# Eigenvalue counts by signs of leading minors, and leaf sweeps spread over more stages of VectorE

**Trace summary.** The page is one execution under the profiler, slowest core; times in us unless marked ns, Lnnn a source line. Parts: engine busy times, 40 slices in busy tenths (PEclk is TensorE's granted clock), DMA queues, the critical chain, the costliest instruction groups (busy, mean ns, idle before and its releaser), DMA issues.

```text
span 699.0 us, 13951 instructions; the slowest of 8 cores (696.5 to 699.0 us)
## 1 busy us (share of the span) xinstructions
PE 400.2 (57%) x2444; PEld 320.5 (46%) x2444; DVE 630.2 (90%) x4706; ACT 247.9 (35%) x965; POOL 283.0 (40%) x1166
## 2 busy tenths in 40 slices
PE   4999776766555443332235000003765599999995
PEld 3887665655444333221124000002643477777774
DVE  6778999999999999999997999999989588888883
ACT  1222211333333433333322122002993155455542
POOL 1665555666665555555530001000433044444441
PEclk9999999999999999999999999999995599999997
DMA  5000000000000000000000000000230012111221
GB/s 96 1 2 2 0 2 0 3 1 1 3 2 1 2 1 3 1 1 2 2 0 1 0 1 3 12 0 29 72 103 12 0 30 57 57 58 57 62 72 38
DMA packets 9404, 13.87 MB, mean 20 GB/s; under 512 B 2666, under 2 KB 3298, under 8 KB 9315
## 3 DMA queue, kind: packets, MB, share of 16 engines
q1 hardware_dynamic: 9315, 12.97, 6.8%
HBM read 9.03 MB, written 3.93 MB: 19 GB/s over the span
## 4 chain that ended last, share of the span: by engine, by line
DVE 64%; PE 26%; issue 6%; ACT 2%; POOL 1%; DMA 1%; POOLq 0%; DVEq 0%; SPq 0%; ACTq 0%
PE bank L2342 10%; DVE yv L1180 3%; DVE bank L1171 2%; DVE F L1213 2%; DVE Qs L567 2%; DVE Qs L572 2%; DVE rq L558 2%; DVE bank L1164 2%; DVE bank L1201 2%; PE bank L2407 2%; DVE rq L564 2%; DVE q L1218 2%; DVE qg L1232 2%; DVE lf L951 2%; PE bank L2173 2%
## 5 line engine op out<-in xcount | busy, mean ns | idle before, releaser
L2198 PE MATMUL bank<-F,yv 119*119 119x2 f32 (+58 forms) x236 | 42.8, 250 | 103.9 <-DVE yv L1180 102.2
L1805 ACT ACTIVATE sq<-bank 119x1 f32<-119x1 f32 (+58 forms) x118 | 19.5, 165 | 228.6 <-PE bank L2190 228.6
L2198 PEld LDWEIGHTS bank<-F,yv 119*119 119x119 f32 (+58 forms) x236 | 32.6, 192 | 125.0 <-DVE yv L1180 125.0
L2173 PE MATMUL bank<-C,F 118*118 118x118 f32 (+58 forms) x236 | 53.4, 322 | 40.3 <-DVE F L1208 39.7
L2097 POOL TENSOR_TENSOR prn<-pr,rsum 128x512 f32<-128x512 f32 x32 | 33.2, 1057 | 55.8 <-DVE rsum L1715 55.8
L2173 PEld LDWEIGHTS bank<-C,F 118*118 118x118 f32 (+58 forms) x236 | 32.2, 191 | 50.0 <-DVE F L1208 48.6
L2181 PE MATMUL bank<-C,F 118*118 118x118 f32 (+58 forms) x236 | 51.4, 313 | 0.0
L2004 POOL TENSOR_TENSOR colp<-LQ,RPS 118x1 f32<-118x1 f32 (+58 forms) x117 | 21.9, 187 | 71.7 <-ACT RPS L1767 71.6
L2194 PE MATMUL bank<-F,LQ 119*119 119x1 f32 (+58 forms) x236 | 40.5, 240 | 0.0
L2211 PE MATMUL bank<-C,cols 118*118 118x1 f32 (+58 forms) x234 | 40.3, 240 | 0.1
L1775 ACT ACTIVATE RXS<-bank,qg 118x118 f32<-118x118 f32 (+58 forms) x118 | 35.5, 301 | 12.5 <-DVE qg L1232 11.4
(11 more groups left out here) (572 smaller groups left out, 1718.0 us busy)
## 6 DMA issues: line engine op xcount, KB each, us to landing
xin<-in_x_dram SPq DMA_DIRECT2D x16, 240.0 KB, 3.0
xres<-in_x_dram SPq DMA_DIRECT2D x16, 240.0 KB, 3.0
out_dram<-res SPq DMA_DIRECT2D x16, 240.0 KB, 2.6
w_sb<-in_L_gnn_W_dram SPq DMA_DIRECT2D x2, 256.0 KB
C<-consts_dram SPq DMA_DIRECT2D x1, 326.0 KB, 4.2
gwb<-in_L_gnn_g_w_dram SPq DMA_DIRECT2D x1, 60.0 KB
thb<-in_L_gnn_th_w_dram SPq DMA_DIRECT2D x1, 60.0 KB
phb<-in_L_gnn_ph_w_dram SPq DMA_DIRECT2D x1, 60.0 KB
```

The lines of the kernel that those rows point to most:

```text
L2173: mm(bank[0][0:n, 0:n], spread(F[0:n, 3 * k + 4:3 * k + 5], n), ident[0:n, 0:n], start=True, stop=True).then_inc(s_row, 1)
L2198: mm(bank[4][0:m, k:k + 129:128], spread(yv[0:m, k:k + 1], m), F[0:m, 3 * k + 2:3 * k + 4], start=True, stop=True).then_inc(s_dy, 1)
```

**Starting point.**

| what | before |
|---|---|
| median of 3 runs | 701.38 us (701.04 to 701.53) |
| the profiled execution, its own time | 700.8 us |
| its span, slowest of 8 cores | 699.0 us |
| VectorE busy | 630.2 us (90%) |
| TensorE busy | 400.2 us (57%) |
| ScalarE busy, GpSimd busy | 247.9 us, 283.0 us |
| chain that ended last, VectorE / TensorE | 64% / 26% |
| VectorE busy, 384 to 420 us and 432 to 472 us | 36.00 of 36 us, 39.85 of 40 us |
| longest wait of VectorE, 360 to 565 us: L1021 for ScalarE L1791 | 4.3 us, once |
| first elimination, chain from L730 to L788 | 473.92 to 491.61 us: 17.7 us |
| second elimination, chain from L742 to L788 | 508.26 to 520.74 us: 12.5 us |

**Task.**

```python
h = jnp.maximum(_layernorm(x, axis=-1), 0.0)          # x: 128 x 120 x 512
# _L0_gnn_ref(h, adj, ...):
degv = A.sum(axis=0) + A.sum(axis=1) - jnp.diagonal(A)
dinv = degv ** (-0.5)
Ln = dinv[:, None] * (jnp.diag(degv) - A) * dinv[None, :]
_, U = jnp.linalg.eigh(Ln)                             # 120 x 120, signs of columns included
agg = jnp.einsum('vn,bvd->bnd', U, h)
out = jax.nn.relu(agg @ W1 + b1) @ W2 + b2
...                                                    # non-local block: theta, phi, g, softmax, batch norm
return x + jnp.einsum('nv,bvd->bnd', U, z) + z
```

**Change tried.** Counting in the call for the whole matrix (`call == 2`) goes by leading minors: two three-term recurrences, p_i = q_i p_(i-1) - e_i^2 p_(i-2), run from both ends in one instruction over [128, 2, tried]; every fifth step is divided by the minor before it. Negative signs are taken once, changes of sign between neighbours counted at the end. The late sweeps start with the turning of the matrix, which becomes a generator; the power series on ScalarE is cut into two factors behind each late sweep; and `leaf_signs` follows the sweeps in the bracketing.

```diff
-LATE_FROM = 52
+HALF_N = N // 2
+MINORS = 5
+COUPLED = 1e-13
...
+                if call == 2:
+                    ch.wait()
+                    ch.mark(TS(NC[:, 0, :], nE2[:, 0:HALF_N], -COUPLED, None, ALU.min))
+                    ch.mark(TS(NC[:, 1, 1:HALF_N], nE2[:, HALF_N + 1:N][:, ::-1], -COUPLED, None, ALU.min))
...
+                def minors(tried):
...
+                    for g, rows in ((0, a[:, 0:HALF_N]), (1, a[:, HALF_N:N][:, ::-1])):
+                        ch.mark(TT(Q[:, g], by_shift(rows, HALF_N, tried), by_row(sg[:, 0:tried], HALF_N, tried), ALU.subtract))
+                        yield
+                    ch.mark(dve.memset(flags[:, :, 0:tried], 0.0))
+                    for i in range(1, HALF_N):
+                        begins, after_begin, more = i % MINORS == 0, i % MINORS == 1, i + 1 < HALF_N
+                        ch.wait()
+                        ch.mark(TT(by_q, Q[:, :, i, :], Q[:, :, i - 1, :], ALU.mult))
+                        if begins:
+                            ch.mark(dve.reciprocal(over, Q[:, :, i - 1, :]))
+                        elif more:
+                            ch.mark(TT(by_e[(i + 1) % 2], Q[:, :, i - 1, :], coupling(i + 1), ALU.mult))
+                        yield
+                        ch.wait(back=1 if begins or more else 0)
+                        ch.mark(TT(Q[:, :, i, :], by_q, coupling(i) if after_begin else by_e[i % 2], ALU.add))
+                        if begins:
+                            ch.wait(back=1)
+                            ch.mark(TS(held, over, 1e30, -1e30, ALU.min, ALU.max))
+                            yield
+
+                            ch.wait()
+                            ch.mark(TT(Q[:, :, i, :], Q[:, :, i, :], held, ALU.mult))
+                        yield
...
+                    ch.mark(TS(here, flat, 0.0, None, ALU.is_lt))
...
+                    ch.mark(TT(middle_, middle_, last_, ALU.not_equal))
...
+                    ch.mark(TT(flat, here, ahead, ALU.not_equal))
...
+                    ch.mark(dve.tensor_reduce(cnt[:, 0:tried], shifted(Qs, N, tried).rearrange("p i k -> p k i"), AX, ALU.add))
...
+                counted_by = counts if call == 1 else minors
-                yield from counts(TRIED_FIRST)
+                yield from counted_by(TRIED_FIRST)
-                yield from counts(TRIED)
+                yield from counted_by(TRIED)
...
+            def matrix_turned():
...
             def late_sweeps():
 
-                for j in range(LATE_FROM):
-                    yield
                 for j in range((STEPS - SWEEP_AT) * SLOTS, SWEEPS * 2 * SLOTS):
...
-                yield
-                yield
-                yield
+                for _ in range(24):
+                    yield
...
-            run(bisect(ch, 2, N, a, e, an, bank[2][:, 0:1]), sweeps)
+            run(matrix_turned(), sweeps)
+            run(bisect(ch, 2, N, a, e, an, bank[2][:, 0:1]), itertools.chain(sweeps, signs))
...
-            for j in range(FACTORS):
+            def power(j):
...
             for s in range((STEPS - SWEEP_AT) // 2, SWEEPS):
                 leaf_sign(s)
                 leaf_root(s)
                 leaf_entries(s)
+                late = s - (STEPS - SWEEP_AT) // 2
+                for j in range(2 * late, min(2 * late + 2, FACTORS)):
+                    power(j)
+                if late == FACTORS // 2:
+                    act.wait_ge(s_pw, FACTORS + 3)
+                    act.activation(QT[0:N, :], bank[5][0:N, 0:N], ACT.Copy).then_inc(s_Q, 1)
```

More of the change, by code:

```diff
@@ L10 @@
 from contextlib import ExitStack
+import itertools
 import numpy as np
@@ L200, in gnn_block @@
         Qs = sb("Qs", P, N * TRIED_MOST)
+        FL = sb("FL", P, N // MINORS * (MINORS + 1) * TRIED_MOST)
+        NC = sb("NC", P, 2, HALF_N)
+        mt = sb("mt", P, 3, 2, TRIED_MOST)
+        mr = sb("mr", P, 2, 2, TRIED_MOST)
         Qu = sb("Qu", P, LEAF * TRIED_LAST)
@@ L589, in counts, with coupling @@
                     ch.wait()
+                def minors(tried):
+                    Q = Qs[:, 0:N * tried].rearrange("p (g i k) -> p g i k", g=2, k=tried)
+                    flat = Qs[:, 0:N * tried].rearrange("p (b r) -> p b r", b=N // MINORS)
+                    flags = FL[:, 0:N // MINORS * (MINORS + 1) * tried].rearrange("p (b r) -> p b r", b=N // MINORS)
+                    here, ahead = flags[:, :, tried:(MINORS + 1) * tried], flags[:, :, 0:MINORS * tried]
+                    by_q = mt[:, 0, :, 0:tried]
+                    by_e = mt[:, 1, :, 0:tried], mt[:, 2, :, 0:tried]
+                    over, held = mr[:, 0, :, 0:tried], mr[:, 1, :, 0:tried]
+                    both = mt[:, 1:3, 0, 0:tried]
+                    def coupling(i):
+                        return NC[:, :, i].unsqueeze(2).broadcast_to([P, 2, tried])
+                    for g, rows in ((0, a[:, 0:HALF_N]), (1, a[:, HALF_N:N][:, ::-1])):
[20 more added lines that the diff above has]
+                        yield
+                    ch.wait()
+                    ch.mark(TT(both, Q[:, 0, HALF_N - 2:HALF_N, :], Q[:, 1, HALF_N - 2:HALF_N, :], ALU.mult))
+                    yield
+                    ch.wait()
+                    ch.mark(STT(out=Q[:, 0, HALF_N - 1, :], in0=both[:, 0, :], scalar=nE2[:, HALF_N:HALF_N + 1],
+                                in1=both[:, 1, :], op0=ALU.mult, op1=ALU.add))
+                    yield
+                    ch.wait()
+                    ch.mark(TS(here, flat, 0.0, None, ALU.is_lt))
+                    yield
+                    middle_ = FL[:, (N // 2 // MINORS * (MINORS + 1) - 1) * tried:N // 2 // MINORS * (MINORS + 1) * tried]
+                    last_ = FL[:, (N // MINORS * (MINORS + 1) - 1) * tried:N // MINORS * (MINORS + 1) * tried]
+                    ch.wait()
+                    ch.mark(TT(middle_, middle_, last_, ALU.not_equal))
+                    yield
+                    ch.wait()
+                    ch.mark(TT(flat, here, ahead, ALU.not_equal))
+                    yield
+                    ch.wait()
+                    ch.mark(dve.tensor_reduce(cnt[:, 0:tried], shifted(Qs, N, tried).rearrange("p i k -> p k i"), AX, ALU.add))
+                    yield
+                    ch.wait()
@@ L1234, in _ @@
                 leaf_part(k, 11)
[L1236 to L1266, removed]
+            def matrix_turned():
+                ch.mark(dve.tensor_copy(TR[0:1, N + 1:N + 1 + STEPS], SG[0:1, :]))
+                yield
+                ch.mark(TT(TR[0:1, 1:1 + STEPS], SB[0:1, :], SB[0:1, :], ALU.mult))
+                ch.mark(dve.tensor_copy(TR[0:1, 2 * N - 1:2 * N], x_(STEPS, 1)))
+                yield
+                dve.wait_ge(s_A, STEPS)
+                ch.mark(dve.tensor_copy(TR[0:1, N - 1:N], A1[0:1, 0:1]))
+                dve.wait_ge(s_end, 1)
+                ch.mark(dve.tensor_copy(TR[0:1, 0:1], bank[3][0:1, 16:17]))
+                ch.wait(back=3)
+                ch.mark(TT(TR[0:1, 1:1 + STEPS], TR[0:1, 1:1 + STEPS], xy[0:1, :], ALU.mult))
+                yield
+                ch.wait()
+                TS(TR[0:1, 0:N], TR[0:1, 0:N], 1.0, None, ALU.add).then_inc(s_T, 1)
+                X = F[:, 3:3 + 3 * STEPS].rearrange("p (k g) -> p k g", g=3)[0:N, :, 0]
+                ch.mark(TT(V[0:N, :], X, SB[0:N, :], ALU.mult))
+                yield
+                ch.wait()
+                TT(V[0:N, :], ident[0:N, 1:N - 1][:, ::-1], V[0:N, :], ALU.subtract).then_inc(s_V, 1)
+                for _ in range(5):
+                    yield
+                dve.wait_ge(s_T, 2)
+                ch.mark(dve.tensor_copy(T[:, :], bank[3][:, 0:2 * N + 1]))
+                for _ in range(3):
+                    yield
+                VV = bank[2][0:STEPS, 0:STEPS]
+                dve.wait_ge(s_G, 1)
+                ch.mark(TT(VL[0:STEPS, :], VV, ident[0:STEPS, 0:STEPS], ALU.mult))
+                yield
+                ch.wait()
+                ch.mark(dve.tensor_reduce(dg[0:STEPS, 0:1], VL[0:STEPS, :], AX, ALU.add))
+                yield
+                ch.wait()
+                ch.mark(dve.reciprocal(dg[0:STEPS, 1:2], dg[0:STEPS, 0:1]))
+                yield
+                ch.wait()
+                ch.mark(TS(dg[0:STEPS, 2:3], dg[0:STEPS, 1:2], -2.0, None, ALU.mult))
+                yield
+                ch.wait()
+                STT(out=PW[0:STEPS, 0, :], in0=VV, scalar=dg[0:STEPS, 2:3], in1=above[0:STEPS, 0:STEPS],
+                    op0=ALU.mult, op1=ALU.mult).then_inc(s_L, 1)
@@ L1838, in _ @@
                                    scale=dg[0:STEPS, 2:3]).then_inc(s_pc, 1)
-            act.wait_ge(s_pw, FACTORS + 3)
-            act.activation(QT[0:N, :], bank[5][0:N, 0:N], ACT.Copy).then_inc(s_Q, 1)
             for s in range((STEPS - SWEEP_AT) // 2, SWEEPS):
```

**Estimate beforehand.** VectorE was taken to set the end through its two counting loops, the eliminations and the twisted solves. Terms -14 + 2 - 4 + 5 + 2.5 made -8.5 to -9 us, passed on in full: 692 us, range 684 to 699.

**Outcome.** The edit saved 1.6% of the run time.

The changed kernel takes 690.11 us (median of 4 runs, 689.72 to 690.61) against 701.39 us beside it, a ratio of 0.984 (95% interval 0.9823 to 0.9857). Its profiled execution spans 688.2 us on the slowest core.

A forecast was written before the change was run, and what follows sets the result against it.

The forecast's parts named there:

- the wait for ScalarE: VectorE's 4.3 us wait for ScalarE's power series, in the old first loop; forecast inside that loop's near 52 us.
- the first count: First counting loop on VectorE: near 52 us with its wait, 38 us by minors, so 14 us given back.
- the step of the elimination: Measure for a regular minors step: product, product, sum on the same 32 elements, 0.46 us; 0.57 us with two slots.
- My price of a slot: One sweep slot beside the counting loops adds about 0.06 us, from 0.21 us a pair against 0.15 us alone.
- The second count: Second counting loop: grows by 2 us, as it now carries the end of the sweeps and most of the signs.
- The passes over all minors: Two passes over all minors, comparison and small joins: add 2 us in the first and 3 us in the second loop.
- Turning, couplings and the short wait: Couplings, sweeps inside the turning and a short wait for ScalarE behind it: add 2 to 3 us.
- The signs: The elimination loses the signs; its first call took 17.7 us with them, the second 12.5 us without; 4 us back.
- The other side: Products wait for each sum, wider operations take 0.20 us beside slots; both loops 46 us or more, 704 us; slower 0.09.

**Why the prediction was right in the main, and where its sum was not.**

**What bounds the kernel.** I forecast that VectorE sets the end through both counts and that a gain there would be passed on in full. It was: VectorE's stages from the end of the turning to the sign matrix got 11.2 us shorter, and the time fell by 11.3 us. TensorE's first product behind the sign matrix started at 537.0 us in place of 548.0 us, after waiting 3.0 us for it in both kernels, as forecast.

**The main cause.** The counts by minors bring nearly all of it: added alone to the kernel before, they gave 690.17 us, where the whole change gave 690.11 us and the rest of the change without them 700.07 us, 1.0 us below the kernel before. They do so not because counting as a whole is shorter. With nothing beside the counts, the kernel with minors took 716.20 us and the one with reciprocals 715.09 us: the loops by minors are 3.3 us shorter there, and the passes behind them and the couplings cost 4.4 us. What minors change is the price of the work beside them. The late sweeps put 216 slots (936 to 1,151 of their schedule; a slot is what is issued at one yield of the counting) beside the two counts. The two counting stages took 104.4 us with these slots and 82.7 us without them by reciprocals, 93.4 and 83.5 us by minors. The same slots thus cost 21.7 us beside reciprocals, 4.3 us of it the wait for ScalarE, and 9.9 us beside minors: 0.080 us a slot without that wait ((21.7 - 4.3) / 216) against 0.046 us. So cheaper slots give 7.5 us, the wait 4.3 us, and the counting itself takes 1.1 us more: 10.7 us in sum, where 10.9 us were measured with minors alone. How a slot gets cheaper is read from the chain: a product of minors that waits for the sum ahead of it takes 0.18 us, and 0.09 to 0.10 us when an operation of a sweep stands in between.

**The sum.** I forecast 8.5 to 9 us, by a median of 692 us; 11.3 us were measured, inside the range. The mis-sized term is the first count, which was to give back 14 us and gave 16.4 us: from its first subtraction to the test of signs it took 53.7 us before and 37.3 us after. I had priced five pairs of rows with their slots at 4 x 0.57 + 0.95 = 3.23 us, from the step of the elimination alone plus 0.06 us a slot; they took (405.10 - 374.93) / 10 = 3.02 us, read from one rescaling to the tenth behind it. The step of the elimination, 0.46 us, was a good measure: alone, a regular step took 0.43 us with 10 shifts and 0.45 us with 16, and the five pairs 2.55 and 2.74 us. The slots were most of the error: eleven of them added 3.02 - 2.55 = 0.47 us, 0.043 us each.

My price of a slot was also taken from unlike operations: 0.21 us for an operation of 10 shifts with a slot, less 0.15 us for one of 16 shifts alone. With nothing beside it, an operation of 10 shifts took 0.131 us, so that a slot beside reciprocals cost 0.077 us. With that price the same working would have forecast some 2.6 us less in the first count (an estimate: eleven slots 0.02 us dearer, about twelve times). That the sum came as near as it did is thus in part luck: one price for both recurrences lay between the two true ones.

**The second count** was to grow by 2 us and grew by 1.6 us (429.8 to the test of signs at 468.2 before, 417.9 to 457.9 after). **The passes over all minors** were to cost 2 and 3 us and cost 2.0 and 2.4 us. **Turning, couplings and the short wait** were to cost 2 to 3 us and cost 2.3 us. **The signs** were to give back 4 us in the eliminations; the stages behind the counts got 3.2 us shorter. With the signs alone moved back, those stages were 3.1 us longer and the second count 2.3 us shorter. Moving the signs thus brought 0.8 us by the stages and 0.9 us by the medians (691.00 against 690.11 us), no more than the spread of either kernel's runs.

**The wait for ScalarE.** I counted its 4.3 us as a gift of the new order. The runs show it otherwise: with minors alone, in the old order, it did not occur. The old order held the sweeps back by 52 yields, and the yields of the minors come further apart (five pairs of rows alone: 2.55 us for 11 of them, 0.23 us each, against 0.13 us by reciprocals). So VectorE had the input of ScalarE's first late root ready at 382.10 us in place of 377.49 us, and ScalarE's power series, ahead of it in program order, ended at 381.89 us. And with the wait cut to 1.1 us but reciprocals kept, the time was 700.07 us: most of what was saved there was paid back by the slots and signs that came to stand beside the second count.

**The other side** that I named, products that wait for each sum and wider operations at 0.20 us beside slots, did not come about: from the first subtraction to the test of signs the counts took 37.3 and 40.0 us, not 46 us or more. The waits exist (0.18 us), but the slots fill them.

**What to carry to other kernels.**

When independent work is interleaved with a recurrence, price the pair, not the parts: a form that is slower alone can win, if its waits hold the other work and it needs fewer instructions for the same rows. Before crediting a reordering on a full engine with an idle wait that it removes, ask where the moved instructions will stand: here the moved signs made the second count by reciprocals 6.1 us longer and the stages behind it 4.3 us shorter. Test the parts of a combined change one by one: here one part, the minors, carried nearly the whole gain.

**What the runs showed of the hardware.**

VectorE's products of 20 elements on each partition follow each other in 0.09 to 0.10 us when nothing is waited for, and take 0.18 us when the product waits by a semaphore for the operation right ahead of it. The Trainium skill, in "Vector Engine (DVE) Microarchitecture Reference", section 5.2, gives about 75 ns for an instruction plus 1.04 ns a column; that makes 96 ns here, an estimate from that page, and the trace agrees with its 0.09 us for the product that waits for nothing new. Not every narrow operation reaches that pace: the reciprocals and multiply-adds of 10 elements took 0.12 to 0.14 us each, one behind the other. In "VectorE: DVE Perf Modes", section "The DRAIN you can't avoid", the Trainium skill reports that eight copies took the same time with a semaphore after each as with one after the last. This trace differs for narrow dependent products: the wait costs some 0.09 us, and one operation in between hides it; here the measurement decides.

The granted TensorE clock stood at its lower level (0.5, which is 1.2 GHz) from about 501 to 549 us after and from about 526 to 560 us before. TensorE had been busy for 1.1 of the last 6 us ahead of the fall after, and for 3.9 of the last 6.5 us before; ahead of the rise it was busy for 9.8 of 12 us after and 9.5 of 11.7 us before. In both kernels the clock rose some 12 us behind the sign matrix, and the batches behind it took 151 us in both, so that the longer stretch at the lower level neither cost nor gave time.
